# Tree scan of a state-space layer: compact level arrays, copies on ScalarE, one job for all sequences from the fourth level on

**Trace summary.** The page is one execution under the profiler, slowest core; times in us unless marked ns, Lnnn a source line. Parts: engine busy times, 40 slices in busy tenths (PEclk is TensorE's granted clock), DMA queues, the critical chain, the costliest instruction groups (busy, mean ns, idle before and its releaser), DMA issues.

```text
span 1145.7 us, 11934 instructions
## 1 busy us (share of the span) xinstructions
PE 820.9 (72%) x4246; PEld 498.5 (44%) x4248; DVE 629.6 (55%) x1476; ACT 357.1 (31%) x551; POOL 237.7 (21%) x229
## 2 busy tenths in 40 slices
PE   3998492578888899999997992568798821192116
PEld 2443262155554644586464962225465421141114
DVE  5244937566773221141145248466586397678876
ACT  2457313054555311103330001415465530151023
POOL 3605084011111000013048607311011100000000
PEclk9999696588999999999998595759798965586557
DMA  6330099946920100003020009688580000000002
GB/s 218 92 115 32 8 101 126 143 73 77 105 63 3 74 0 1 0 1 110 0 83 28 1 1 111 101 123 84 63 94 5 2 0 0 0 1 0 0 1 74
DMA packets 113014, 60.54 MB, mean 53 GB/s; under 512 B 38112, under 2 KB 110560, under 8 KB 112704
## 3 DMA queue, kind: packets, MB, share of 16 engines
q1 hardware_dynamic: 111424, 58.95, 32.8%
q0 software_dynamic: 1536, 0.87, 0.4%
HBM read 44.68 MB, written 15.07 MB: 52 GB/s over the span
## 4 chain that ended last, share of the span: by engine, by line
PE 49%; DVE 20%; issue 18%; DMA 8%; ACT 2%; POOL 1%; SPq 1%; DVEq 0%; POOLq 0%
PE ps L1181 14%; PE ps L1320 7%; PE ps L1192 6%; PE ps L1376 6%; DVE m_neg L857 5%; PE ps L1264 3%; PE ps L1252 3%; DMA arena<-m_dram 3%; DVE xn L757 3%; PE ps L1246 2%; DMA m_dram<-m_rows 2%; PE ps L1280 2%; DVE stats L747 1%; DMA arena<-q_dram 1%; PE ps L1303 1%
## 5 line engine op out<-in xcount | busy, mean ns | idle before, releaser
L857 DVE TENSOR_REDUCE m_neg<-ps 128x2 f32<-128x512 f32 x256 | 159.5, 684 | 65.7 <-PE ps L1246 65.6
L654 ACT ACTIVATE xn<-ps 128x512 f32<-128x512 f32 x256 | 134.4, 601 | 136.8 <-PE ps L1252 136.3
L1181 PE MATMUL ps<-arena,wA 128*128 128x512 f32 x352 | 155.0, 603 | 19.7 <-DVE arena L833 19.7
L1246 PE MATMUL ps<-arena 97*128 97x256 bf16 x512 | 115.2, 317 | 41.8 <-DMA arena<-q_dram 37.3
L1252 PE MATMUL ps<-arena 100*128 100x256 bf16 x512 | 100.6, 289 | 43.4 <-DMA arena<-m_dram 39.9
L1181 PEld LDWEIGHTS ps<-arena,wA 128*128 128x128 f32 x352 | 68.1, 194 | 105.2 <-issue 84.3
L1417 PE MATMUL ps<-part,ones_f 128*128 128x3 f32 (+1 forms) x76 | 22.3, 364 | 119.0 <-DVE xn L957 109.7
L1320 PE MATMUL ps<-arena,wB 128*128 128x512 f32 x192 | 82.6, 592 | 0.0
L1246 PEld LDWEIGHTS ps<-arena 97*128 97x128 bf16 x512 | 48.0, 106 | 77.7 <-issue 38.8
L1252 PEld LDWEIGHTS ps<-arena 100*128 100x128 bf16 x512 | 48.9, 102 | 67.8 <-issue 27.7
L1417 PEld LDWEIGHTS ps<-part,ones_f 128*128 128x128 f32 x76 | 19.0, 311 | 122.8 <-DVE xn L957 113.1
(11 more groups left out here) (174 smaller groups left out, 1268.1 us busy)
## 6 DMA issues: line engine op xcount, KB each, us to landing
arena<-k_dram SPq DMA_DIRECT2D x96, 128.0 KB, 9.1
arena<-q_dram SPq DMA_DIRECT2D x96, 128.0 KB, 6.4
q_dram<-arena SPq DMA_DIRECT2D x8, 768.0 KB, 8.8
k_dram<-wB SPq DMA_DIRECT2D x4, 768.0 KB, 4.0
k_dram<-arena SPq DMA_DIRECT2D x4, 768.0 KB, 3.7
wA<-in_w_rglru SPq DMA_DIRECT2D x1, 2304.0 KB, 12.9
x<-in_x SPq DMA_DIRECT2D x4, 512.0 KB, 5.8
wB<-in_ctx_T SPq DMA_DIRECT2D x4, 512.0 KB, 7.5
```

What stands on the lines that cost most here:

```text
L654: nc.scalar.activation(probs[:, u % 2, :, h % 4, :], ps[:, bank, :].rearrange("p (k q) -> p k q", k=2), ACT.Exp, scale=DH ** -0.5 if n els ...
L857: nc.vector.tensor_reduce(m_neg[:, b % 2, :, h], ps[:, bank, :].rearrange("p (q k) -> p q k", q=2), AX.X, ALU.max, negate=True).then_inc(s ...
L1181: last = nc.tensor.matmul(ps[:, 2 * g + m, :], wt[:, k, m * P:(m + 1) * P], st[:, k, tok(g)], start=(i == 0), stop=(i == total - 1))
L1246: last = nc.tensor.matmul(ps[:, bank, qt * S:(qt + 1) * S], q[0:R_MAX, h, qt * P:(qt + 1) * P], k[0:R_MAX, h, :], start=True, stop=True)
```

**Old kernel.**

| | before |
|---|---|
| time, median of 3 runs | 1145.39 us (1143.44 to 1150.4) |
| profiled execution: its own time / its span | 1147.6 us / 1145.7 us |
| TensorE matmul busy | 820.9 us (72%), 4246 instructions |
| VectorE busy | 629.6 us (55%) |
| ScalarE busy | 357.1 us (31%) |
| GpSimd busy | 237.7 us (21%) |
| mean granted TensorE clock | 0.833 |
| chain that ended last, TensorE matmuls | 49% |
| of it the scan's matmuls (L1376) | 6% |
| of it the scan's additions (L923) | not among the lines listed |

**Computes.**

```python
def _L1_attn_ref(x, W_u, b_u, W_g, b_g, A, Bm, Cm, D):
    u = gelu(einsum('btd,hd->bth', x, W_u) + b_u) * sigmoid(einsum('btd,hd->bth', x, W_g) + b_g)
    uB = einsum('btd,hd->tbh', u, Bm)
    def step(s, uB_t):
        s = s @ A.T + uB_t
        y = s @ Cm.T + D
        return (s, y)
    _, ys = jax.lax.scan(step, s0, uB)          # s0 = 0
    return transpose(ys, (1, 0, 2))
...
x = x + _L1_attn_ref(_layernorm(x), ...)
x = x + _L1_xattn_ref(_layernorm(x), ctx_1024, mask, ...)
```

**Patch.** Level l > 0 of the tree gets an array of its own in a slot of the arena, with its tokens side by side; `uB` is level 0. On the way up, the product is added to the odd positions of level l and the sum is written to level l + 1. On the way down, ScalarE copies level l + 1 into the odd positions of level l, and VectorE adds products to the even ones in place. TensorE reads every second element on the way up and adjacent elements on the way down. Levels 0 to 2 are still cut into two jobs of four sequences; levels 3 to 5 and the chain are one job of eight sequences each. The PSUM banks rotate over four pairs, and a new semaphore `scan_odd` counts the copies.

```diff
@@ -24,16 +24,26 @@
 GELU_MIN = 0.17
 TIE = 1.0001
 TREE = 6
-HALVES = 2
-
-
-def scan_steps():
-
-
-    up = [(l, 2 ** (l + 1) - 1, 2 ** (l + 1), S >> (l + 1)) for l in range(TREE)]
-    chain = [(TREE, (n + 1) * 2 ** TREE - 1, 1, 1) for n in range(1, S >> TREE)]
-    down = [(l, 3 * 2 ** l - 1, 2 ** (l + 1), (S >> (l + 1)) - 1) for l in reversed(range(TREE))]
-    return up + chain + down
+SPLIT = 3
+
+
+def scan_jobs():
+
+
+    stages = [("up", l) for l in range(TREE)] + [("end", n) for n in range(1, S >> TREE)] + [("down", l) for l in reversed(range(TREE))]
+    return [(stage, l, b, n) for stage, l in stages for b, n in (((0, 4), (4, 4)) if stage != "end" and l < SPLIT else ((0, NB),))]
+
+
+def last_before(jobs, i, of=None):
+
+
+    stage, l, b, n = jobs[i]
+    for j in reversed(range(i)):
+        if jobs[j][:2] != (stage, l) and jobs[j][2] < b + n and b < jobs[j][2] + jobs[j][3] and (of is None or jobs[j][:2] == of):
+            return j
+    return None
+
+
 QMAX, QMIN = 127.0, -128.0
 EPS = 1e-5
 ROUND = 1.5 * 2.0 ** 23
@@ -242,7 +252,13 @@
 
         xn3T, gelu_u, sig_g, uB, sT = feat(0), feat(1), feat(2), feat(3), feat(4)
         powers = slots(6).rearrange("p (s f k m) -> p s f k m", s=4, f=2, k=KD)
-        uB_t = uB.rearrange("p k (b t) -> p k b t", b=NB)
+        tree = feat(4)
+
+        def level(l):
+
+            at = TOK - 2 * (TOK >> l)
+            return (tree[:, :, at:at + (TOK >> l)] if l else uB).rearrange("p k (b t) -> p k b t", b=NB)
+
 
         ctxT, xn4T = feat(7), feat(7)
         qk_w = wB[:, 0:1024].rearrange("p (k w m) -> p k w m", k=KD, w=2)
@@ -302,7 +318,7 @@
         xnT_done, ffn_scaled, gu_mm, silu_done, h_mul, dn_mm = (sem(n) for n in ("xnT_done", "ffn_scaled", "gu_mm", "silu_done", "h_mul", "dn_mm"))
         pow_mm, pow_done, wu_mm, wu_done, wg_mm, wg_done, us_done, bm_mm, uB_done = (
             sem(n) for n in ("pow_mm", "pow_done", "wu_mm", "wu_done", "wg_mm", "wg_done", "us_done", "bm_mm", "uB_done"))
-        scan_mm, scan_done, y_mm = (sem(n) for n in ("scan_mm", "scan_done", "y_mm"))
+        scan_mm, scan_done, scan_odd, y_mm = (sem(n) for n in ("scan_mm", "scan_done", "scan_odd", "y_mm"))
         k1_mm, v1_mm, v1_done, v1_masked, q1_mm = (
             sem(n) for n in ("k1_mm", "v1_mm", "v1_done", "v1_masked", "q1_mm"))
         h5_done, wsum_part, wsum_mm, gamma_step, wtern_step, f1_mm, f1_gelu, f2_mm, out_stored = (
@@ -696,6 +712,14 @@
                 act.wait_ge(k1_mm, g + 1)
                 part1("k1", g, pair(g), cols[:, C_KB:C_KB + 2])
                 part2("k1", g)
+            jobs = scan_jobs()
+            downs = [j for j, job in enumerate(jobs) if job[0] == "down"]
+            for i, (stage, l, b, n) in enumerate(jobs):
+                if stage == "down":
+                    act.wait_ge(scan_done, KD * (last_before(jobs, i) + 1))
+                    if l + 1 < TREE:
+                        act.wait_ge(scan_odd, downs.index(last_before(jobs, i)) + 1)
+                    nc.scalar.activation(level(l)[:, :, b:b + n, 1::2], level(l + 1)[:, :, b:b + n, :], ACT.Copy).then_inc(scan_odd, 1)
             for g in range(NG):
                 transposed(4, xn4T, xnT_done, g)
             for g in range(NG):
@@ -915,13 +939,17 @@
                 nc.vector.reciprocal(qs[:, c + 2:c + 3], qs[:, c + 1:c + 2]).then_inc(gamma_step, 1)
 
             dve.wait_ge(uB_done, NG)
-            for i, (l, first, every, n) in enumerate(scan_steps()):
-                for h in range(HALVES):
-                    for k in range(KD):
-                        at = uB_t[:, k, 4 * h:4 * h + 4, first:first + every * (n - 1) + 1:every]
-                        dve.wait_ge(scan_mm, 4 * i + 2 * h + k + 1)
-                        nc.vector.tensor_tensor(at, at, ps[:, 4 * (i % 2) + 2 * h + k, 0:4 * n].rearrange("p (b t) -> p b t", b=4),
-                                                ALU.add).then_inc(scan_done, 1)
+            for i, (stage, l, b, n) in enumerate(scan_jobs()):
+                for k in range(KD):
+                    xl = level(TREE if stage == "end" else l)[:, k, b:b + n, :]
+                    if stage == "up":
+                        new, old = level(l + 1)[:, k, b:b + n, :], xl[:, :, 1::2]
+                    else:
+                        new = old = xl[:, :, l] if stage == "end" else xl[:, :, 2::2]
+                    dve.wait_ge(scan_mm, KD * i + k + 1)
+                    c = n * (S >> (l + 1)) - (n if stage == "down" else 0)
+                    got = ps[:, 2 * (i % 4) + k, 0:n] if stage == "end" else ps[:, 2 * (i % 4) + k, 0:c].rearrange("p (b t) -> p b t", b=n)
+                    nc.vector.tensor_tensor(new, old, got, ALU.add).then_inc(scan_done, 1)
             layer_norm(4, residual(3, y_mm, lambda g: 12 + g + 1))
             for g in range(NG):
                 rest("q1", g, pair(g), cols[:, C_QB:C_QB + 2])
@@ -1366,19 +1394,30 @@
                 nc.tensor.matmul(ps[:, 7 - n, 0:1], ones_f[:, :], qs[:, 10 + 3 * n:11 + 3 * n], start=True, stop=True).then_inc(wsum_mm, 1)
 
             powT = [wA[:, 4]] + [powers[:, i, 0] for i in range(4)] + [wA[:, 6], wA[:, 8]]
-            for i, (l, first, every, n) in enumerate(scan_steps()):
-                for h in range(HALVES):
-                    for k in range(KD):
-                        if i:
-                            pe.wait_ge(scan_done, 4 * (i - 1) + 2 * h + k + 1)
-                        rhs = uB_t[:, k, 4 * h:4 * h + 4, first - 2 ** l:first - 2 ** l + every * (n - 1) + 1:every]
-                        for m in range(KD):
-                            last = nc.tensor.matmul(ps[:, 4 * (i % 2) + 2 * h + m, 0:4 * n], powT[l][:, k, m * P:(m + 1) * P], rhs,
-                                                    start=(k == 0), stop=(k == KD - 1))
-                            if k == KD - 1:
-                                last.then_inc(scan_mm, 1)
-            for g in range(NG):
-                pe.wait_ge(scan_done, 4 * (len(scan_steps()) - 1) + (2 if g == 0 else 4))
+            jobs = scan_jobs()
+            downs = [j for j, job in enumerate(jobs) if job[0] == "down"]
+            for i, (stage, l, b, n) in enumerate(jobs):
+                for k in range(KD):
+                    if last_before(jobs, i) is not None:
+                        pe.wait_ge(scan_done, KD * last_before(jobs, i) + k + 1)
+                    if stage == "down" and l + 1 < TREE and k == 0:
+                        pe.wait_ge(scan_odd, downs.index(last_before(jobs, i, ("down", l + 1))) + 1)
+                    if stage == "up":
+                        rhs = level(l)[:, k, b:b + n, 0::2]
+                    elif stage == "end":
+                        rhs = level(TREE)[:, k, :, l - 1]
+                    else:
+                        rhs = level(l + 1)[:, k, b:b + n, 0:(S >> (l + 1)) - 1]
+                    c = n if stage == "end" else n * (S >> (l + 1)) - (n if stage == "down" else 0)
+                    for m in range(KD):
+                        last = nc.tensor.matmul(ps[:, 2 * (i % 4) + m, 0:c], powT[TREE if stage == "end" else l][:, k, m * P:(m + 1) * P], rhs,
+                                                start=(k == 0), stop=(k == KD - 1))
+                        if k == KD - 1:
+                            last.then_inc(scan_mm, 1)
+            for g in range(NG):
+                done = [j for j in range(len(jobs)) if j % 4 == g or j == len(jobs) - 2 + g // 2]
+                pe.wait_ge(scan_done, KD * (done[-1] + 1))
+                pe.wait_ge(scan_odd, len(downs) - 1 + g // 2)
                 tokens(g, wA[:, 3], uB, KD, y_mm)
             for g in range(NG):
                 pe.wait_ge(resid[3], g + 1)
```

**Outcome.** New time over old: 0.9873, so faster.

| | before | after |
|---|---|---|
| median of 4 runs, first set | 1144.41 us (1133.25 to 1150.4) | 1130.59 us (1119.43 to 1136.17) |
| ratio, 95% interval | | 0.9873 [0.9824, 0.9922] |
| profiled execution: its own time / its span | 1147.6 / 1145.7 us | 1136.17 / 1134.3 us |
| TensorE matmul busy | 820.9 us, 4246 instructions | 802.6 us, 4176 instructions |
| ScalarE busy | 357.1 us | 362.6 us |

The ratio leaves out runs over 1.5% above the fastest of the same kernel; since runs spread evenly over more than that (25 of the kernel before from 1122.76 to 1156.01 us in the second set, 14 of them left out), the mean of all runs is given too from the second set on.

What follows compares the result with a forecast made beforehand. The prediction took the scan's matmuls on TensorE to bound the end of the kernel. Fewer instructions (13 us) plus compact arrays (11) less low clock (3) made 21 us saved, so 1124 us, range 1118 to 1131.

Steps and rivals of the forecast that it cites:

- the 1% that was given 0.91: Whole kernel: faster by over 1% was given a chance of 0.91, within 1% 0.07, slower by over 1% 0.02.
- Only the scan is on the path there, and TensorE bounds it: Scan: its matmuls alone hold the path for 64.88 us, with ScalarE idle and VectorE mostly waiting for TensorE.
- The copies on ScalarE: Scan: the copies run beside the eight matmuls of their own job, with no wait for them expected.
- Half the instructions in the narrow steps, 13 us: Levels 3 to 5 and chain: nine steps of about 27 us; halving instructions removes 13.5 us, 13 after exposed additions.
- Exposed additions, 0.6 us: Narrow steps: additions no longer hidden cost 0.2 us in each of three upward steps, none at half clock.
- Halved steps at levels 1 and 2, 11 us less 3 for the clock: Levels 1 and 2, up and down: compact arrays save about 11 us; low clock on the way down returns about 3.
- The clock at half to the end, 1146 us: Scan end and output matmuls: half clock throughout adds 3.7 + 7.4 + 13.8 us, eating the whole gain; strongest way to none.
- Almost all of it reaches the end: Whole kernel: almost everything saved in the scan's matmuls, 21 us by the sum, should reach the end.

**Why the prediction was right.**

The forecast was 1124 us, 21 us less, within 1118 to 1131; measured were 1130.59 us, 14 us less, 0.4 us inside the upper end. The ratio of 0.9873 is a gain of 1.3%, clear of none at all, but its interval (0.9824 to 0.9922) also holds gains under the 1% that was given 0.91. What was right is the scan; that the whole kernel stayed in the range is partly luck.

The main cause of the measured gain is that TensorE spends less time in the scan, for two reasons: half as many matmul instructions in the nine narrow steps (27.1 us before, 12.6 after), and compact arrays in place of elements four and eight apart in levels 1 and 2 (8.7 us with them alone). Scan and output matmuls together took 78.7 us in both traces of the kernel before and 56.6 to 57.1 us in the three of the changed one, 21.7 us less in the first pair.

**Only the scan is on the path there, and TensorE bounds it.** Held. The chain before was one piece of 64.88 us of scan matmuls; after, it is still TensorE but for the additions at hand-overs. The copies on ScalarE, forecast to cost nothing, cost nothing: with each copy of levels 1 to 5 made twice the scan took 42.78 us, with single ones 42.89.

**Half the instructions in the narrow steps, 13 us.** The mechanism held, the size was somewhat low. With the joined jobs alone, in place on `uB`, the nine narrow steps took 15.1 us, 12 less, and the scan lost 10.0 us. Together with the compact arrays they took 12.6 us, about 14 less. The rest above the forecast is the clock: the three chain steps were priced at half clock, and with both parts together they came early enough to run almost wholly at full clock (3.3 us for 24 instructions). With the joined jobs alone they ran at half clock (5.1 us for the same 24).

**Exposed additions, 0.6 us.** Held, with one left out: TensorE was idle for 1.3 us of the scan's 43.0, about 0.5 at the hand-overs and 0.8 ahead of the output matmuls, which now wait for the last addition. That last wait was not in the sum. At half clock none is exposed, as forecast.

**Halved steps at levels 1 and 2, 11 us less 3 for the clock.** Held. Before, the upward and downward steps of level 1 took 7.4 and 7.3 us, those of level 2 3.9 and 3.9, together 22.5; the downward ones:

```profile
L1376 PE MATMUL ps<-arena 128*128 128x252 f32 x16 | 7.3, 625 | 0.0
L1376 PE MATMUL ps<-arena 128*128 128x124 f32 x16 | 3.9, 414 | 0.0
```

With the compact arrays alone the four took 3.8 + 3.6 + 2.0 + 3.6 = 13.0 us, the last one, downward level 2, at half clock. The whole scan lost 8.7 us by it with not one instruction fewer. The Trainium skill, Advanced Engine Details and Errata, section SBUF Cachelines, says that a line of SBUF has 16 bytes and that two reads must fall in one to keep full speed. By that rule fp32 elements two apart are free and four apart are not. The traces agree in the main: 508 columns two apart cost 7.4 us, 252 columns four apart 7.3, and 252 adjacent ones 3.6. Two apart was not wholly free: 508 columns fell from 7.4 to 7.0 us when they became adjacent.

**The clock at half to the end, 1146 us.** Did not happen: it was 1.00 from 652.5 us through the output matmuls, which took 14.1 us (13.83 before). The price does not add up either: 3.7 + 7.4 + 13.8 us on top of 1124 are 1149 us; only less the 3 us already counted for the clock are they 1146.

**Almost all of it reaches the end.** This step is the weak one. By means of all runs the kernel gained 13.9, 12.9 and 21.4 us in three sets, where the traces show 21.7 in the scan. Part of the gap may be the measurement: one kernel in two sets on one chip had means of 1147.2 and 1153.2 us. Part may be the first attention, the attention of the first layer, which ends more than 200 us ahead of the scan and which the change does not touch. It took 186.9 and 192.3 us before, and 198.2, 201.9 and 190.3 after (201.6 with doubled copies). One short one among four, in the fastest of five runs, says that the changed kernel is not tied to the long stage, but four draws can't rule out that it falls into it more often. Whether anything is given back there, and by what, stays open; so does the kernel with the joined jobs alone in place, whose scan was 10.0 us shorter while its mean fell by 1.6. No kernel was made that changes only the layout of the program.

**What to carry to other kernels.**

Where matmuls with few columns (here up to 64) run back to back, count instructions, not columns: joining two independent halves was worth nearly half of their time (27.1 us fell to 15.1 with nothing else changed). It costs only the additions that the other half had hidden, and at half clock none showed. In a tree or a butterfly on fp32 data, write each level compactly into its own array when the engine off the path can do the copying: going from two elements apart to four apart doubled the time of a matmul per column (508 columns in 7.4 us, 252 in 7.3), and the in-place form pays it on every level below the widest that still has enough columns to matter. A gain that the trace of its own stage shows to 0.5 us can come out unclear in the whole time: here it was 13 to 21 of 21.7 us, beside stages with round trips through memory that vary by 9 to 16 us. Lay several traces out by stage before looking for a mechanism that eats it.

**What the runs showed of the hardware that was not expected.**

The granted clock fell to 0.50 while TensorE was busy without a gap, in the steps with few columns (14.00 of 14.00 us busy from 636 to 650 us before). With both parts it fell 21 to 22 us after the first scan matmul in all four traces (doubled copies included). The chain steps began there after 18.5 to 19 us, so it fell towards their end, and their 24 instructions of 8 columns took 3.3 to 3.7 us. With the joined jobs alone on the in-place array the chain steps began 25.1 us after the first matmul, the granted clock over them was 0.52, and they took 5.1 us. So the time removed ahead of the chain steps made them cheaper as well, with both parts in place. Shorter wide steps alone did not do it: with compact arrays and the halves kept the clock fell already after 18.4 us, and the chain steps took 10.4 us as before. What sets the moment of the fall stays open.

VectorE pays for distance too: its additions of 256 elements took 621 ns on the in-place array, four elements apart, and 422 ns with the compact ones, which read every second element and write side by side. These additions were not on the path in either kernel.

The whole-kernel times of one program spread over 33 us in 25 runs, more than the 21.7 us that the scan gained, and one trace explains only its own run.
